# Patch convolution at the head of a transformer layer: order of image and weight loads, of transposes and of weight centring

### What is the reference?

```python
def _shift4(x):
    pad = lambda a, spec: jnp.pad(a, spec)
    right = pad(x[:, :, :-1, :], ((0, 0), (0, 0), (1, 0), (0, 0)))
    left = pad(x[:, :, 1:, :], ((0, 0), (0, 0), (0, 1), (0, 0)))
    down = pad(x[:, :-1, :, :], ((0, 0), (1, 0), (0, 0), (0, 0)))
    up = pad(x[:, 1:, :, :], ((0, 0), (0, 1), (0, 0), (0, 0)))
    return [right, left, down, up]

xs = jnp.concatenate([x, *_shift4(x)], axis=-1)           # 15 channels
y = conv(xs, conv_w, strides=(16, 16)) + conv_b           # conv_w: 16 x 16 x 15 x 128
y = layernorm(y) * gamma + beta                           # over the 128 features
h = y @ dense_w + dense_b
h = concatenate([cls_tok, h])                             # 37 tokens an image
h = h + spiking_attention(layernorm(h))                   # 8 heads, all values rounded to 0..4
h = h + experts(layernorm(h))                             # top 2 of 8 experts, 128 -> 512 -> 128
```

### What was edited?

Both image halves are requested before any convolution weights. Four memsets that the weight blocks need move from GpSimd to VectorE, so that GpSimd's requests (the halo weights first) start at once. VectorE centres the halo tiles 6 and 7 first, gathers image half 1 next, and only then sums weight half 0, which it centres tile by tile. TensorE transposes tiles 3 to 5 before the first product, with 17 and 9 filler products in place of 18, and the halo tiles before the third product; each product waits for its own tile by the table `WK_AT`. The first two expert requests no longer wait for the last transpose, but for the readers of the image that they overwrite.

```diff
+WK_AT = (3, 4, 5, 8, 8, 8, 1, 2)
...
             for m in range(2):
                 nc.sync.dma_start(xin[:, 1 + 8 * m:9 + 8 * m, :], bands[:, 8 * m:8 * m + 8, :]).then_inc(s_x[m], 16)
+            for m in range(2):
                 shifted(m, 0, 0, 128 * m, 128 * m + 128)
                 sp.wait_ge(wpads, 2 * m + 2)
...
-            sp.wait_ge(xt_ps, 8)
+            sp.wait_ge(halo_ok, 4)
+            sp.wait_ge(px_act, 2)
+            sp.wait_ge(px_dve, 4)
...
             pair_first(0)
             pair_head(0)
+            sp.wait_ge(xt_ps, 8)
             pair_second(0)
...
         def _(pool):
-
-            for s, rows, m in ((2, slice(0, 32), 0), (4, slice(0, 32), 0), (1, slice(96, 128), 1), (3, slice(96, 128), 1)):
-                nc.gpsimd.memset(wsh[rows, s, m, :], 0.0).then_inc(wpads, 1)
...
             for k in range(3):
                 turn_own(k)
-            stay_awake(18, 7)
+            stay_awake(17, 7)
+            for k in range(3, 6):
+                turn_own(k)
+            stay_awake(9, 7)
 
             for at, k in enumerate(ORDER):
-                if at == 3:
-                    for own_k in range(3, 6):
-                        turn_own(own_k)
+                if at == 2:
                     pe.wait_ge(halo_ok, 4)
                     turn(6)
                     turn(7)
...
-                pe.wait_ge(wk_ok, at + 1)
+                pe.wait_ge(wk_ok, WK_AT[k])
                 pe.wait_ge(xt_sb, k + 1)
...
-            for tile_, val in ((ones[:, :], 1.0), (twos[:, :], 2.0), (sq[:, :], 1.0), (kvs[:, :, TOK:PAD], 0.0),
+            for tile_, val in ((ones[:, :], 1.0), (twos[:, :], 2.0)):
+                nc.vector.memset(tile_, val).then_inc(tails, 1)
+            for s, rows, m in ((2, slice(0, 32), 0), (4, slice(0, 32), 0), (1, slice(96, 128), 1), (3, slice(96, 128), 1)):
+                nc.vector.memset(wsh[rows, s, m, :], 0.0).then_inc(wpads, 1)
+            for tile_, val in ((sq[:, :], 1.0), (kvs[:, :, TOK:PAD], 0.0),
...
             own_pixels(0)
+            dve.wait_ge(s_whalo, 128)
+            centred(6, 7, 128)
+            centred(7, 8, 64)
+            own_pixels(1)
             dve.wait_ge(s_cst, 16)
             for m in range(2):
...
-                centred(3 * m, 3 * m + 3, 128)
                 if m == 0:
-                    own_pixels(1)
-                if m == 0:
-                    dve.wait_ge(s_whalo, 128)
-                    centred(6, 7, 128)
-                    centred(7, 8, 64)
+                    for k in range(3):
+                        centred(k, k + 1, 128)
+                else:
+                    centred(3, 6, 128)
```

### Where does the old version spend its time?

The page is one execution under the profiler, slowest core; times in us unless marked ns, Lnnn a source line. Parts: engine busy times, 40 slices in busy tenths (PEclk is TensorE's granted clock), DMA queues, the critical chain, the costliest instruction groups (busy, mean ns, idle before and its releaser), DMA issues.

```text
span 131.2 us, 2971 instructions
## 1 busy us (share of the span) xinstructions
PE 118.3 (90%) x1025; PEld 108.6 (83%) x1025; DVE 97.7 (74%) x287; ACT 81.7 (62%) x269; POOL 66.7 (51%) x70
## 2 busy tenths in 40 slices
PE   4999898999988879798999999999999999998850
PEld 4999786788976768597888899899999999998740
DVE  6354899458789899768995735878788796978763
ACT  0444337175879888579654688697785857467320
POOL 8955632137003003424549799987966444063840
PEclk9999999999599999999999999999999999999995
DMA  4999953999989400000000043000000000000003
GB/s 99 272 303 280 264 160 89 179 258 376 299 261 352 116 0 5 7 0 0 0 7 1 2 77 84 7 2 0 1 0 6 0 0 0 0 5 2 0 2 92
DMA packets 10805, 11.85 MB, mean 90 GB/s; under 512 B 1363, under 2 KB 8410, under 8 KB 10598
## 3 DMA queue, kind: packets, MB, share of 16 engines
q1 hardware_dynamic: 10042, 11.18, 30.9%
q10 hardware_dynamic: 396, 0.37, 1.1%
q0 software_dynamic: 352, 0.12, 0.5%
HBM read 11.33 MB, written 0.30 MB: 89 GB/s over the span
## 4 chain that ended last, share of the span: by engine, by line
PE 53%; DVE 22%; ACT 9%; DMA 7%; issue 4%; SPq 1%; POOL 1%; DVEq 0%; ACTq 0%; POOLq 0%
PE PS L772 16%; PE PS L791 14%; PE PS L592 7%; DMA wsh<-in_L_tok_conv_w_dram 7%; DVE hs L1457 3%; PE PS L622 3%; PE PS L808 3%; PE PS L627 2%; PE PS L818 2%; ACT XT L891 2%; ACT hs L1055 1%; DVE A L1391 1%; ACT spare L920 1%; DVE ysum L1478 1%; DVE bnst L1308 1%
## 5 line engine op out<-in xcount | busy, mean ns | idle before, releaser
L1457 DVE SCALAR_TENSOR_TENSOR hs<-PS,hs 128x592 fp32r<-128x592 f32 x32 | 24.6, 772 | 12.5 <-ACT hs L1055 12.4
L772 PE MATMUL PS<-X3p,parts 128*128 128x296 f32 x192 | 31.7, 306 | 1.0 <-DVE hs L1457 0.4
L1055 ACT ACTIVATE hs<-PS 128x592 fp32r<-128x592 f32 x32 | 21.3, 666 | 16.5 <-PE PS L791 14.1
L772 PEld LDWEIGHTS PS<-X3p,parts 128*128 128x128 f32 x192 | 27.2, 188 | 3.1 <-DVE hs L1457 1.8
L791 PE MATMUL PS<-hs,parts 128*128 128x296 f32 x168 | 27.9, 302 | 0.1
L791 PEld LDWEIGHTS PS<-hs,parts 128*128 128x128 f32 x168 | 24.2, 188 | 0.3 <-issue 0.3
L462 POOL TENSOR_TENSOR parts<-raw,parts 128x512 fp32r<-128x512 f32 x8 | 10.3, 1287 | 19.7 <-ACT parts L928 9.7
L540 PE MATMUL PS<-cst 128*128 128x128 f32 x104 | 13.5, 279 | 0.5 <-ACT pre L1003 0.5
L448 POOL TENSOR_TENSOR parts<-cen,parts 128x512 fp32r<-128x512 f32 x7 | 9.0, 1290 | 9.1 <-ACT parts L932 6.1
L458 POOL TENSOR_TENSOR raw<-raw,head 128x512 f32<-128x512 f32 x8 | 10.5, 1328 | 5.9 <-PE PS L622 3.7
L540 PEld LDWEIGHTS PS<-cst 128*128 128x128 f32 x104 | 12.4, 192 | 1.0 <-ACT pre L1003 0.7
(11 more groups left out here) (220 smaller groups left out, 216.5 us busy)
## 6 DMA issues: line engine op xcount, KB each, us to landing
raw<-in_L_ffn_w_dram SPq DMA_DIRECT2D x8, 512.0 KB, 8.2
head<-in_L_ffn_w_dram SPq DMA_DIRECT2D x4, 512.0 KB, 8.2
xin<-in_x_dram SPq DMA_DIRECT2D x2, 864.0 KB, 8.8
wsh<-in_L_tok_conv_w_dram SPq DMA_DIRECT2D x6, 192.0 KB, 9.7
wsh<-in_L_tok_conv_w_dram SPq DMA_DIRECT2D x4, 168.0 KB, 9.6
gbc<-in_L_ffn_gamma_dram SPq DMA_DIRECT2D x1, 512.0 KB
out_dram<-acc SPq DMA_DIRECT2D x2, 128.0 KB, 1.8
wt<-in_L_attn_Wqkv_dram SPq DMA_DIRECT2D x1, 192.0 KB, 10.7
```

Source lines behind the costliest of these rows:

```text
L772: mm = nc.tensor.matmul(PS[:, first_bank(e, f) + n, 0:TOK // 2], w[i], X3p[:, j, HALVES[n]], start=(i + j == 0), stop=(j == 1))
L1055: nc.scalar.activation(in_halves(hs[:, 0, f, :]), halves(first_bank(e, f)), ACT.Relu).then_inc(hi_ok, 1)
L1457: nc.vector.scalar_tensor_tensor(in_halves(hs[:, 1, f, :]), halves(first_bank(e, f)), 0.0, in_halves(hs[:, 0, f, :]).bitcast(F32), ALU.max ...
```

### How fast was the old version?

| what | value |
|---|---|
| median of 3 runs | 134.94 us (134.56 to 138.25) |
| the profiled execution's own time | 133.07 us |
| its span | 131.2 us |
| PE, DVE, ACT, POOL busy | 90%, 74%, 62%, 51% |
| expert weights (raw) first requested | 20.74 us |
| DMA share at 16 to 18, 18 to 20, 20 to 22 us | 1.09, 0.09, 0.07 |
| granted clock at 31 to 32, 33 to 36, 37 to 38 us | 1.00, 0.50, 1.00 |

### What did the forecast say?

The prediction took TensorE's in-order instructions and the arrival of convolution weights as the bound; eight more fillers cost 1.9 us, filled gaps were about 0.8, net about +1.1 us, giving 135.9 us, range 133.9 to 137.4.

### What happened to the run time?

The kernel now needs 3.6% more time.

The changed kernel takes 139.47 us (median of 5 runs, 137.64 to 143.12), the kernel before 134.56 us beside it (5 runs, 132.90 to 138.25). The ratio is 1.036, with a 95% interval of 1.028 to 1.044: about 4.8 us slower. The profiled execution took 137.94 us, its span is 136.1 us where it was 131.2. Medians and ranges here take in every run; ratios with an interval compare only the fast ones, those within 1.5% of the fastest of their kernel.

A forecast was written before the change was run, and what follows sets the result against it.

The forecast's parts named there:

- late case: At the convolution, VectorE's centred weights come at the late end, 19.3 for the first and 24.9 us for the last; another microsecond lost.
- 1.9 us for more fillers: On TensorE around the transposes of tiles 3 to 5, eight more filler products were said to cost 1.9 us.
- The first product starts at about 18.35, whatever the loads do: TensorE ahead of the convolution: from 8.97, transposes and fillers take 9.4 us and alone set the first product's start.
- just able to follow: VectorE ahead of the products: its first weights come at 17.8 to 19.3 us, its last at 23.4 to 24.9.
- The prediction's own sum: TensorE from the first product: eight products (8.5), halo transposes (1.17) and two small ones (0.3) end the convolution near 28.3.
- The halo weights were put at 11.5 to 13 us: Loads ahead of the convolution: requested up to 1.5 us sooner, with 6.6 to 8.1 us to land, they arrive near then.
- VectorE's list: Behind the halo weights' landing: 1.4 us halo centring, 1.7 pixels, 4.8 sums, 2.4 and 1.6 centring.
- The expert weights: Loads for the experts come about 4 us sooner while queues were idle; no wait on the path, so nothing counted.
- The strongest way to a faster end: After the convolution, the half-clock stretch near 33 to 36 us does not come; gives back up to 1.7 us, for 134.3.

### Why was the prediction wrong?

The prediction was 135.9 us, between 133.9 and 137.4; the time was 139.47. It had the direction (slower), and sized the delay of the convolution at 1.1 us, or 2 in its late case, where 3.76 were measured. The direction was in good part luck: the 1.1 was made of 1.9 us for more fillers, which cost nothing. Only the late case, in which VectorE comes late with its weights, is of the kind that was measured.

**The main cause.** VectorE could sum the convolution weights only from 17.12 us on instead of 9.29, so that TensorE's first product started at 20.96 instead of 15.04, 5.92 us later. The transposes of tiles 3 to 5, which now stood ahead of it, and a gap that was gone made the stretch from the first product to the last shorter: 9.83 us instead of 11.99. 5.92 - 2.16 = 3.76 us is what the convolution lost. The 5.92 have two parts. With the wait for the halo weights and their centring put behind the sums of weight half 0 in the changed kernel, the first product started at 18.89: 2.07 us belong to the order of VectorE. The other 3.85 remain, because the first sum there waits until 15.06 for weight blocks that stand behind both image halves. That the two overlap is seen from each alone in the kernel before: the request order alone made the first product 4.82 us late, the early halo wait alone 5.11.

**"The first product starts at about 18.35, whatever the loads do" failed.** This was the step on which the sum stood. It counted TensorE's transposes and fillers, 9.4 us, and took VectorE as just able to follow, with its first weights at 17.8 to 19.3; the late end of that was already later than 18.35. They came at 20.91: beyond 19.3, 1.1 us are the later landing of the halo weights and the rest is mainly the sums of half 0, which took 3.0 us instead of 2.4. The start came 2.61 us later than predicted. TensorE waited 1.09 us for pixels and 0.97 us for weights, and its sequence began at 9.56 instead of 8.97, 0.59 later, for a reason not isolated. With the early wait gone the fillers still ended 0.74 us before the first product. The fillers never set the start. From the first product to the last the forecast was right: 10 us, and 9.83 were measured. The prediction's own sum ended near 28.3, which is 1.3 us later than 27.03 and not the 1.1 that it went on with, and two small products put at 0.3 us take 0.5.

**The halo weights were put at 11.5 to 13 us and landed at 14.1.** The prediction took the old landing times from the new, earlier requests. The last request went out at 5.11 instead of 6.05, and the time to landing rose to 8.6 to 9.1 us from 6.6 to 8.1. The last one landed near 14.1 us in both kernels: with the DMA engines full and 0.9 MB more image ahead, an earlier request did not land earlier. The Trainium skill, page "DMA: Bandwidth & Descriptors", section "Issuing engines are not separate DMA queues", says that requests of scalar, sync and GpSimd all run on the same 16 engines and interleave; the trace agrees, as GpSimd's requests got slower when only SyncE's order changed (8.0 to 8.7 us to landing with the images first alone, 6.8 to 8.2 with the old order of loads and the early wait alone).

**What the wait for the halo weights held back was followed for the weights, not for the pixels.** The prediction began VectorE's list at the landing of the halo weights, with 1.4 us of halo centring and 1.7 us of pixels behind it. By these figures the pixels came at 14.6 to 16.1 us and TensorE wanted them at 14.6, yet no wait for them was counted. VectorE stood 5.23 us in that wait while image half 1 already lay there. With the pixels ahead of the wait the first product came 1.17 us sooner.

**The fillers were counted as 1.9 us lost; this failed too.** In the changed kernel TensorE waited 0.97 us behind its last filler, so they cost nothing. With 18 fillers instead of 26, in the kernel with the halo centring behind half 0, TensorE idled 3.21 us and was granted 0.58 of the clock from 19 to 23 us, and the first two tiles took 1.68 us more. The Trainium skill, "TensorE: Matmul & The Clock Gate", section "HAM oscillation — how this bites in real kernels", describes this: a wait for data lets the clock fall and the next products start cold. The trace agrees: two tiles took 3.89 us there and 2.21 with 26 fillers.

**The expert weights** were requested 1.65 us sooner (19.09 instead of 20.74), not 4, since the wait for the halo tiles ended late. After the convolution the gap narrows by 0.5 us up to the attention's projections and by 0.4 behind the start of the experts. What brought this was not isolated; more than that the earlier weights can't have given, unless something else took it back.

**The rest, 4.9 - 3.76 = 1.1 us in the profiled spans, is a net of three terms.** 2.0 us were lost between the attention's projections and the experts, where the changed kernel had the half clock near 58 to 61 and 65 to 68 us and the kernel before had none; the nine products of the output projection took 2.31 us instead of 1.29 there. The 0.5 and the 0.4 us just named were won back. The strongest way to a faster end, that the stretch near 33 to 36 us would not come, did not happen either: it came at 37 to 40. A plain delay of 3.91 us in the kernel before brought 3.8 us on medians and, in the execution profiled, no half clock between 57 and 69 us, but 1.6 us more lost in a longer stretch before 42. Fifteen other executions of the kernel before had spans of 130.7 to 137.0 us at mean clocks of 0.976 to 0.918; two near the changed kernel's 0.951, at 0.947 and 0.948, took 132.4 and 132.6, 1.2 to 1.4 above the profiled 131.2. So 1.1 us are within what that kernel shows by itself. Whether the change itself calls for these later stretches, or they fell there by chance, stays open.

### What carries over to other kernels?

An in-order engine that is given an early wait for a late transfer holds back all that stands behind it, also work whose data has landed: put waits in the order in which the data lands, not in the order in which the consumer wants it. When loads fill the queues, moving one ahead delays the others: the blocks behind 0.9 MB of image held VectorE until 15.06 us instead of 12.18. So ask first which engine's longest chain hangs on the one moved back: here 4 us of sums and centring stood behind the weight blocks and a mere 1.3 us of copies behind the image. What a reordering saves downstream (2.16 us here) must be set against the latest of all gates at its head, each read as an absolute time of landing.

### What did the runs show of the hardware?

- TensorE's idle time ahead of the products cost twice. Around waits of 3.21, 4.95 and 4.50 us the granted clock went to 0.5 for 3.4, 3.4 and 6.8 us (in the last from 17.9 us on, still in the wait), and two tiles took 3.89 us instead of 2.21, or three 4.66 and 5.35 instead of 3.18. Where TensorE's waits were 0.74 to 1.19 us the clock stayed at 1.00 to the end of the convolution.
- A GpSimd subtraction of 1.3 us held up the VectorE instruction beside it. The centring of three tiles took 1.55 us in the changed kernel (the subtraction ran from 25.46 to 26.72), and 0.56 us in the kernel before, where the subtraction ran from 22.10 to 23.42 and the cast of `identb` took 1.29 us instead of 0.21. Both lay off the path. With the halo centring behind weight half 0 the same subtraction fell on a sum of half 1 (1.61 us instead of 0.56), and the last three products waited for it.
